# Row scatters before the first output, and the tables, first weights and last outputs moved, in a graph and expert kernel

## What was changed

All seven groups are scattered before output 0. Destinations are placed at slot 17 of a group's own count instead of 19, with the three routing steps in one slot. The early table is made in three slots after group 3, in the unused `xg`; the late table, before in expert steps 0 and 1, is made in pieces after steps 4 to 12. The weights of slots 0 and 1 are prepared in the graph stage's last slots. The x rows of group 6 go to `hbuf`, so their load waits for no ring buffer. The features are stored in two parts, group 0's first. The outputs of slots 54 and 55 go through the bias, the scaling and GpSimd by halves, and outputs 52 and 53 are scaled ahead of the gelus of steps 54 and 55.

```diff
 ROUTE_SLOT = 16
-PLACE_SLOT = 19
+PLACE_SLOT = 17
...
@@ -244,6 +243,9 @@
         steps_a = w2h[:, 0:cols_a * LO // 2].bitcast(BF16).rearrange("p (c j t) -> p c j t", j=LO, t=QUAD)
         steps_b = w1r[:, 0:cols_b * LO // 2].bitcast(BF16).rearrange("p (c j t) -> p c j t", j=LO, t=QUAD)
 
+        last_x = hbuf[:, :, :, :].rearrange("p b k n -> p (b k n)")[:, 0:GROUP * D].rearrange("p (j d) -> p j d", d=D)
+        assert GROUPS - RINGS == 2 and 2 * KH * TILE >= GROUP * D
...
         slot_f = view(at_cmp + 2 * SLOT_TILES * E, SLOT_TILES)
         same_e = view(at_cmp + 2 * SLOT_TILES * E + SLOT_TILES, SLOT_TILES)
+
+        table = xg[:, :, :, :].rearrange("p b h r -> p (b h r)")
+        early_a = table[:, 0:EARLY * E].rearrange("p (s e) -> p s e", e=E)
+        early_b = table[:, EARLY * E:2 * EARLY * E].rearrange("p (s e) -> p s e", e=E)
+        early_same = table[:, 2 * EARLY * E + EARLY:2 * EARLY * E + 2 * EARLY]
+        early_f = table[:, 2 * EARLY * E:2 * EARLY * E + EARLY]
 
         at_late = at_cmp + 2 * SLOT_TILES * E + 2 * SLOT_TILES
...
@@ -342,8 +348,9 @@
             sp.dma_start(routed[SPARE_AT:SPARE_AT + TILE, :].rearrange("(p h) r -> p h r", h=2), pad_rows[:]).then_inc(S["spare_sent"], 16)
 
             def load_x(g):
+                to = ring[g % RINGS][:, :, 0:D] if g + 1 < GROUPS else last_x
                 for rows, j, part in node_parts(x, GROUP * g, GROUP):
-                    sp.dma_start(ring[g % RINGS][0:rows, j, 0:D], part).then_inc(x_in[g % RINGS], 16)
+                    sp.dma_start(to[0:rows, j, :], part).then_inc(x_in[g % RINGS], 16)
 
...
             sp.wait_ge(S["feats_ready"], 1)
-            sp.dma_start(feat_dram.rearrange("r (h l) -> h r l", l=LO),
-                         fparts[:, :, :, :].rearrange("p q f l -> p (q f) l")).then_inc(S["feat_kept"], 16)
-            load_x(1)
+            kept = feat_dram.rearrange("r (h l) -> h r l", l=LO)
+            parts = fparts[:, :, :, :].rearrange("p q f l -> p (q f) l")
+            first = GROUP * P // LO
+            sp.dma_start(kept[0:first], parts[0:first]).then_inc(S["feat_kept"], 16)
             sp.wait_ge(S["feat_kept"], 16)
             sp.wait_ge(S["bias_moved"], 48)
             load_features(0)
+            sp.dma_start(kept[first:HI], parts[first:HI]).then_inc(S["feat_kept"], 16)
+            load_x(1)
+            sp.wait_ge(S["feat_kept"], 32)
             load_features(1)
             for g in range(2, RINGS):
                 load_x(g)
...
@@ -387,9 +398,12 @@
                     load_features(g + 2)
                 if 1 <= g <= E // 2:
                     load_w1(2 * g - 2, 2 * g)
-                if g >= 3 and g + 2 < GROUPS:
-                    sp.wait_ge(sent[g - 3], 32 * GROUP)
-                    load_x(g + 2)
+                if g == 2:
+                    sp.wait_ge(S["consts"], 1)
+                    load_x(GROUPS - 1)
+                if g == 3:
+                    sp.wait_ge(sent[0], 32 * GROUP)
+                    load_x(RINGS)
 
 
             def load_slot(s, b, n=TILE):
...
@@ -519,9 +534,8 @@
                             out=routed[:, :], out_offset=bass.IndirectOffsetOnAxis(dest[0:rows, g % RINGS, k, j:j + 1], 0),
                             in_=ring[g % RINGS][0:rows, j, :], in_offset=None).then_inc(sent[g % RINGS], 16)
 
-            for g in range(GROUPS - 2):
+            for g in range(GROUPS):
                 scatter(g)
...
@@ -550,18 +564,24 @@
                 q, count = store_of(t)
                 pool.wait_ge(x1_kept[q], count)
             pool.wait_ge(S["rows_zeroed"], 16)
-            for s in range(12):
-                send_y(s, s % 4, s % 8, s + 1, s // 2)
-                g, j = divmod(BETWEEN + s, GROUP)
-                if g < 2:
-                    scatter(GROUPS - 2 + g, j, j + 1)
-            for s in range(12, EARLY):
+            for s in range(EARLY):
                 send_y(s, s % 4, s % 8, s + 1, s // 2)
             with pool.Fori(0, SMALL) as i:
                 for q in range(8):
                     send_y(8 * i + EARLY + q, q % 4, (EARLY + q) % 8, 8 * i + EARLY + q + 1, 4 * i + EARLY // 2 + q // 2, rows_at(q, True))
-            for q in range(4):
+            for q in range(2):
                 send_y(SLOT_TILES - 4 + q, q, (SLOT_TILES - 4 + q) % 8, SLOT_TILES - 3 + q, (SLOT_TILES - 4 + q) // 2)
+            for q in (2, 3):
+                s = SLOT_TILES - 4 + q
+                pool.wait_ge(y_sent[q % 2], 32 * (s // 2))
+                before = pool.value_load(sent_before[0:1, s:s + 1], min_val=32, max_val=16 * SLOT_TILES)
+                pool.wait_ge(y_sent[1 - q % 2], before)
+                carry_waits(s + 1)
+                for h in range(2):
+                    pool.wait_ge(S["y_ready"], 2 * s + 1 + h)
+                    pool.indirect_dma_start(out=out[:, :], out_offset=bass.IndirectOffsetOnAxis(y_row[:, s % 8, h:h + 1], 0),
+                                            in_=ybuf[:, q, h, :], in_offset=None,
+                                            compute_op=ALU.add).then_inc(y_sent[q % 2], 16)
 
 
...
@@ -594,7 +614,19 @@
             act.activation(fw[:, 6, :], fw[:, 9, :], ACT.Sqrt).then_inc(S["sqrt_out"], 1)
 
 
+            def high_weights(s, b, e):
+                if later(s, 2):
+                    act.wait_ge(S["h_ps"], KH * (s - 1))
+                act.copy(w1cur[:, b, 0, :], w1r[:, bass.ds(e * EW, EW)]).then_inc(S["wcur_high"], 1)
+
             for slot in range(LAST_SLOT):
+                if slot == TILES + 2:
+                    act.wait_ge(S["early_table"], 1)
+                    act.wait_ge(S["w1_in"], 16 * E)
+                if slot in (TILES + 2, TILES + 4):
+                    s = (slot - TILES - 2) // 2
+                    e = act.value_load(slot_ei[0:1, s:s + 1], min_val=0, max_val=E - 1)
+                    high_weights(s, s, e)
                 if slot < TILES:
                     t = slot
                     act.wait_ge(S["hid_ps"], t + 1)
...
@@ -665,6 +692,8 @@
             def expert_step(s, q, to_come=4, late=False):
 
                 b, n = q % 2, rows_at(q, late)
+                if to_come <= 2:
+                    scale_y(s - 2, (q - 2) % 4)
                 gelu(s, b, 0, n)
                 gelu(s, b, 1, n)
                 high_h(s, b, n)
...
@@ -674,17 +703,12 @@
                 gelu(s, b, 3, n)
                 if to_come > 1 and later(s, 1):
                     tanh(s + 1, 1 - b)
-                if later(s, 2):
+                if to_come > 2 and later(s, 2):
                     scale_y(s - 2, (q - 2) % 4, rows_at(q - 2, late))
                 if to_come > 2:
                     e = act.value_load(slot_ei[0:1, bass.ds(s + 2, 1)], min_val=0, max_val=E - 1)
                     high_weights(s + 2, b, e)
 
...
@@ -698,8 +722,10 @@
                     expert_step(8 * i + 4 + q, q, late=True)
             for q in range(4):
                 expert_step(SLOT_TILES - 4 + q, q, to_come=4 - q)
-            scale_y(SLOT_TILES - 2, 2)
-            scale_y(SLOT_TILES - 1, 3)
+            for q in (2, 3):
+                for h in range(2):
+                    act.wait_ge(S["yb_half"], 2 * (q - 2) + h + 1)
+                    act.activation(ybuf[:, q, h, :], ybuf[:, q, h, :], ACT.Copy, scale=weight[:, q, h:h + 1]).then_inc(S["y_ready"], 1)
 
 
         @block.vector
...
@@ -888,13 +914,16 @@
                                            cum[:, k % 2, 4 - d:4 + E - d], ALU.add))
                 then(dve.tensor_scalar(jump[:], ntile[:], -float(TILE), float(REGION), ALU.mult, ALU.add))
 
-            def late_counts():
-
-                then(dve.tensor_tensor(jump[:], fill[:], regions[:], ALU.subtract))
-                for kind, most in ((0, P - 1), (1, TILE - 1)):
-                    then(dve.tensor_scalar(cnt_i[:], jump[:], float(most), None, ALU.add))
-                    then(dve.tensor_scalar(ntile_i[:], cnt_i[:], 8, None, ALU.logical_shift_right))
-                    then(dve.tensor_copy(kinds[:, kind * E:(kind + 1) * E], ntile_i[:]))
+            def late_counts(kind):
+
+                if kind == 0:
+                    then(dve.tensor_tensor(jump[:], fill[:], regions[:], ALU.subtract))
+                then(dve.tensor_scalar(cnt_i[:], jump[:], float(TILE - 1 if kind else P - 1), None, ALU.add))
+                then(dve.tensor_scalar(ntile_i[:], cnt_i[:], 8, None, ALU.logical_shift_right))
...
-                then(dve.tensor_tensor(cmp_b[:, 0:n, :], cmp_a[:, 0:n, :], jump[:, :].unsqueeze(1).to_broadcast(size), ALU.mult))
-                dve.tensor_scalar(slot_ei[:, first:end], slot_e[:, first:end], float(E - 1), None, ALU.min)
-                before_table(first, end)
...
-                then(dve.scalar_tensor_tensor(slot_f[:, 0:n], slot_no[:, 0:n], float(TILE), slot_f[:, 0:n], ALU.mult, ALU.add))
+                dve.tensor_reduce(slot_e[:, 0:EARLY], early_a, AX_X, ALU.add)
```

(152 more changed lines are left out.)

2 lines of the change are left out of this document (removed).

## What the kernel has to compute

```python
def reference(x, src, dst, node_vec, ...):          # x: 6250 x 256, dst: 100000
    # graph part, on LN(x)
    deg = zeros(6250).at[dst].add(1.0) / 6249       # degree of each node
    feats = concat([deg*W_deg + b_deg, bet*W_bet + b_bet, clo*W_clo + b_clo, eig*W_eig + b_eig])
    x = x + relu(feats @ W1 + b1) @ W2 + b2         # bet, clo, eig follow from deg and node_vec
    # experts: E = 8, K = 2, D = 256, H = 512
    xn = layernorm(x) * gamma + beta
    w = softmax(top2(xn @ Wr + br))
    for e in range(8):
        h = gelu(xn @ w1[e] + b1[e])
        x = x + (h @ w2[e] + b2[e]) * w[e]          # only for the two experts of the node
    return x
```

## Baseline

| | before |
|---|---|
| time, median of 3 (lowest to highest) | 581.52 us (580.76 to 582.16) |
| profiled execution: time, span | 579.6 us, 577.7 us |
| granted TensorE clock, mean of the span | 0.974 |
| TensorE matmul busy | 518.0 us, 90% |
| VectorE, ScalarE, GpSimd busy | 465.8, 394.7, 319.0 us |
| scatters into `routed` (L518) | 98, mean 1033 ns |
| output scatters (L545) | 108, mean 1721 ns |
| TensorE waiting for `xtl` of VectorE, 200 to 320 us | 5.3 us in 3 waits, longest 4.6 us |
| first expert matmul; last matmul begins | 210.08 us; 563.08 us |

### Profiler output for the unedited kernel

How to read it: one execution, slowest core, us unless ns; L and a number is a source line. 1 busy time by engine, 2 the same in 40 slices (tenths; PEclk the granted TensorE clock), 3 DMA queues, 4 the chain that set the end, 5 groups by cost and what they waited for, 6 DMA issues and landing times.

```text
span 577.7 us, 16081 instructions
## 1 busy us (share of the span) xinstructions
PE 518.0 (90%) x4773; PEld 488.8 (85%) x4774; DVE 465.8 (81%) x1205; ACT 394.7 (68%) x912; POOL 319.0 (55%) x304
## 2 busy tenths in 40 slices
PE   1779879999979986899999999999999999999990
PEld 1659875777767986899999999999999999999990
DVE  5999997677757878888888888888887887888860
ACT  3999602665645565587887887887877878878850
POOL 5000010047777771788888687545956645655565
PEclk9999889999997999799999999999999999999996
DMA  3930038358984482476565566543654553445534
GB/s 68 276 116 2 2 86 260 106 149 268 314 273 159 133 272 69 99 169 131 123 119 94 97 104 89 86 73 64 109 83 73 91 82 83 72 76 94 88 42 51
DMA packets 58190, 68.50 MB, mean 119 GB/s; under 512 B 12963, under 2 KB 44909, under 8 KB 58014
## 3 DMA queue, kind: packets, MB, share of 16 engines
q0 software_dynamic: 20736, 27.13, 26.9%
q1 hardware_dynamic: 37406, 40.78, 24.8%
HBM read 31.52 MB, written 36.34 MB: 117 GB/s over the span
## 4 chain that ended last, share of the span: by engine, by line
PE 61%; DVE 19%; issue 6%; POOL 5%; DMA 5%; ACT 1%; DVEq 1%; POOLq 0%; ACTq 0%; SPq 0%
PE bank L1257 9%; PE bank L1258 9%; PE bank L1259 9%; PE bank L1274 8%; PE bank L1275 8%; PE bank L1273 8%; DVE arena L732 6%; POOL routed L518 5%; PE bank L1244 4%; PE bank L1177 3%; DVE arena L736 2%; DMA arena<-in_x_dram 2%; DMA routed<-arena,dest 1%; DVE xtl L1019 1%; DMA arena<-in_dst_dram 1%
## 5 line engine op out<-in xcount | busy, mean ns | idle before, releaser
L545 POOL DMA_INDIRECT out_dram<-arena,y_row x108 | 185.9, 1721 | 31.1 <-issue 28.5
L649 ACT ACTIVATE hbuf<-bank,b1cur 128x256 f32<-128x256 f32 (+1 forms) x224 | 97.7, 463 | 71.8 <-PE bank L1259 67.7
L518 POOL DMA_INDIRECT routed<-arena,dest x98 | 101.2, 1033 | 75.3 <-DVE dest L870 45.7
L1257 PE MATMUL bank<-xth,w1cur 128*128 128x256 f32 (+1 forms) x448 | 128.7, 287 | 9.5 <-DVE xtl L1019 9.4
L1273 PE MATMUL bank<-w2h,hth 128*128 x432 | 125.8, 291 | 1.8 <-DVE htl L1030 1.8
L1259 PE MATMUL bank<-xth,w1cur 128*128 128x256 f32 (+1 forms) x448 | 127.2, 284 | 0.0
L1258 PE MATMUL bank<-xtl,w1cur 128*128 128x256 f32 (+1 forms) x448 | 127.1, 284 | 0.0
L1274 PE MATMUL bank<-w2l,hth 128*128 x432 | 121.3, 281 | 0.0
L1275 PE MATMUL bank<-w2h,htl 128*128 x432 | 121.3, 281 | 0.0
L1257 PEld LDWEIGHTS bank<-xth,w1cur 128*128 128x128 f32 x448 | 86.4, 193 | 12.1 <-DVE xtl L1019 5.7
L1258 PEld LDWEIGHTS bank<-xtl,w1cur 128*128 128x128 f32 x448 | 86.6, 193 | 0.0
(11 more groups left out here) (212 smaller groups left out, 910.8 us busy)
## 6 DMA issues: line engine op xcount, KB each, us to landing
xg<-routed SPq DMA_DIRECT2D x52, 259.0 KB, 2.9
arena<-in_x_dram SPq DMA_DIRECT2D x6, 896.0 KB, 7.3
w2l<-in_L_ffn_W_dram SPq DMA_DIRECT2D x1, 4096.0 KB, 19.0
w1r<-in_L_ffn_W_dram SPq DMA_DIRECT2D x8, 512.0 KB, 5.3
out_dram<-arena SPq DMA_DIRECT2D x7, 512.0 KB, 4.8
routed<-pad_rows SPq DMA_DIRECT2D x9, 259.0 KB, 3.8
out_dram<-arena SPq DMA_DIRECT2D x6, 384.0 KB, 3.0
out_dram<-arena,y_row POOLq DMA_INDIRECT x108
```

The source lines that it names most:

```text
L518: pool.indirect_dma_start(out=routed[:, :], out_offset=bass.IndirectOffsetOnAxis(dest[0:rows, g % RINGS, k, j:j + 1], 0), in_=ring[g % RIN ...
L545: pool.indirect_dma_start(out=out[:, :], out_offset=bass.IndirectOffsetOnAxis(y_row[:, row, h:h + 1], 0), in_=ybuf[:, q, h, :], in_offset= ...
L649: act.activation(hbuf[:, b, m, 0:n], bank[2 + 2 * b + m // 2][:, (m % 2) * TILE:(m % 2) * TILE + n], ACT.Gelu, bias=b1cur[:, b, m:m + 1]). ...
L1257: pe.matmul(o, w1cur[:, b, 0, cols], xth[:, b, k, 0:n], start=(k == 0), stop=False)
```

## Timing with the edit

New time over old: 1.020, so slower.

The change made the kernel slower: 593.53 us (median of 4, 588.49 to 594.82) against 581.14 us (median of 4, 579.25 to 582.16), a ratio of 1.020 with a 95% interval of 1.014 to 1.027. The profiled execution took 593.45 us, its span 591.4 us.

The account below looks back on a forecast made before the run. The prediction took GpSimd's queue of scatters and outputs, and TensorE in the expert stage, as the bounds. Gains of 1 + 0.8 + 3.5 = 5.3 us off 581.5 gave 576.2 us, range 571.5 to 580.

Parts of the forecast that it names:

- Routing in one slot and places two slots earlier: Graph stage: saves about 1.6 us, less than two slots, since the DVE work stays; expert stage starts that much earlier.
- the landing of 56 scatters: Start of expert stage: slot 0 needs 56 scatters landed, so the stage starts only about 1.6 us earlier.
- All scatters ahead of the first output: GpSimd's queue: 98 scatters put output 0 near 246 us; slot 4's buffer wait takes nearly all of 8 us, 1 us gained.
- Group 6's x without its wait: Graph stage's end: the first x tile of group 6 no longer waits 5.24 us for its load.
- The feature store in two parts: Front of the kernel: the split store gives about 0.8 us.
- Late table spread over later steps: First two expert steps: removes TensorE's 4.6 us stall and two or three us of smaller ones.
- Last outputs by halves: Kernel end: GpSimd's last issue moves from 570.2 to about 566.5 us, counted as 3.5 us.
- The rival named with 583 us: Early expert slots: outputs wait for landings, GpSimd never catches up, slot 4 stall 8 us and more; slower given 0.08.

## Afterwards

### Why the prediction was wrong

The forecast was 576.2 us, between 571.5 and 580; the kernel took 593.53 us against 581.14 us.

**The main cause is the routing put together in one slot with the places right behind it.** With this alone the kernel before took 598.70 us, 18.75 us more than without; the other parts of the change win some 6 us of it back. TensorE takes the places matmuls, which count where each row goes, in their turn among the graph matmuls. It now comes to those of a group about 3 us before VectorE has made the mask that they read: 18.1 us of waits in the change against 1.8 us before. Between 106 and 163 us the granted clock is lower (0.76 and 0.88 in two stretches that had 1.00), and after a stand four graph matmuls take 1.89 us instead of 1.03. The first expert matmul moved from 210.1 to 228.8 us. Giving TensorE 40 unused matmuls ahead of the places in the first five groups brought it back to 219.3 us and the time from 593.5 to 587.3 us, so about half of the delay was clock. The Trainium skill describes this in "TensorE: Matmul & The Clock Gate", section "HAM oscillation — how this bites in real kernels", of a wait on a DMA: the engine "re-throttles" and the next piece starts cold. Here the trace agrees for a wait on VectorE's mask: 3.11 us of standing, then 1.89 us for work of 1.03.

**The failed step: that with "Routing in one slot and places two slots earlier" the expert stage starts about 1.6 us earlier.** It started 18.7 us later. The forecast looked at the delay to the first destinations, and there it was right: from the first graph matmul to them it is 31.8 us, from 33.3. It then took the landing of 56 scatters for the gate of the expert stage, and put nothing for what stands behind the places in TensorE's queue. Those scatters were out at 193.5 us, against 193.0 before, so they did not set the start; the expert stage waited for the graph stage itself, whose last destinations came at 223.6 us, from 204.1. The three steps had stood in three slots, with VectorE's additions to x between them, and with the places at slot 19 the mask was there in time (waits of 0.4 us at most). Moving the places alone back to slot 19 left the expert stage 11 us late and the time at 592.3 us, because the 3 us of routing in one block on VectorE also hold up the additions that the next graph matmuls wait for (7.4 us in four waits). Both the spacing of the steps and their distance to the places were doing work.

**All scatters ahead of the first output: mechanism right, size wrong, and hidden in the measured kernel.** The forecast said that the addition of b2 for slot 4 would lose nearly all of an 8 us gain to a wait for output 0's buffer, free near 255 us, and counted 1 us gained. With the routing put back VectorE was ready for it at 246.4 us, 8.4 us sooner than before (254.8), but the buffer came free only at 260.6. That is a wait of 14.2 us; TensorE stood 13.9 us behind it and then worked at a granted clock of 0.51 from 265 to 270 us. The expert stage was 11 us longer than before, and the kernel took 588.3 us. The mis-sized term is the start of output 0, forecast near 246 us and measured at 253.9. Some 3 us of it lie ahead of the end of the 76th scatter (220.9 us, counted as 217.8), and 4.7 us in the last 22, which took 32.7 us and not 28. Taking outputs and scatters in turn again as well gave 578.9 us, so this order costs 9.4 us there (10.6 when each is taken against the runs of before beside it). In the kernel with the whole change the order costs under 1 us (593.5 against 592.7 us with it undone), since the late graph stage makes output 0 ready only at 243.8 us, when the scatters are nearly out. The two costs overlap and do not add.

**Group 6's x without its wait: right, and without effect on the start of the expert stage.** The wait of 5.24 us for the x load became 0.58 us. With routing and scatter order as before, the first expert matmul still came at 210.4 us, against 210.1 us. Before, TensorE stood 3.4 us behind that load. Now VectorE makes the early table at that point, and TensorE waits 2.4 us for one addition to x; a little later ScalarE makes the first expert weights (two casts of about 1 us), and TensorE waits 2.3 us for the ScalarE work behind them. How much of the gain each of the moved parts takes was not tried apart.

**The feature store in two parts, 0.8 us forecast: there where nothing hides it.** From the store to the load that reads it back it is 2.1 us, from 3.1, and TensorE's wait of 0.70 us for that load is gone. In the whole change the graph stage began at 87.15 us instead of 88.00, and so the first destinations came 2.4 us sooner, 0.8 by this and 1.6 by the routing. With the routing as before it began at 88.30 us, and the first destinations came at 121.65 us, against 121.33: TensorE came to the graph stage straight from a fixed row of unused matmuls, and no longer from the wait for the features.

**Late table spread over later steps: right in kind.** TensorE's 4.6 us wait for `xtl`, the low parts of the rows that VectorE makes, is gone; the longest is 1.1 us. But the waits of this kind still sum to 8.4 us, against 9.4, as more short ones come. The expert stage from first to last matmul is 3.4 us shorter with the whole change, and 3.0 us with routing and scatter order put back (there in an execution 4.4 us faster than that kernel's median), less than the 6.6 to 7.6 us assumed.

**Last outputs by halves: right, 2.6 us where 3.5 were forecast** (570.2 to 566.5 is 3.7; the sum has 3.5). From the start of the last matmul to the end of the last output issue it is 6.0 us, from 8.6. GpSimd's last four issues stand 1.86 to 1.93 us apart before and after, so what changed is when the first of them goes: from 1.4 us behind the start of the last matmul to 1.2 us ahead of it.

**The rival named with 583 us** was, on GpSimd, a queue of outputs that never catches up, with a stall of 8 us and more at slot 4. In the measured kernel that addition waited 0.9 us, and for VectorE itself; what cost the time was ahead of the expert stage. With the routing put back the stall was there, with 14.2 us, but for another reason: output 0 stood behind the scatters. No rival named the routing.

### What to carry to other kernels

Before a step is moved closer to its consumer, look at what is queued behind the consumer on its engine: a chain of dependent small operations that saves two slots of delay for one reader can stop everything behind another. The routing cut into pieces between VectorE's steady additions was worth 18.75 us here, and a wait of 3 us on TensorE once a group cost 4.3 to 5.4 us a group, because the clock fell with it (2.7 us with the clock held). When one part of a change is undone, expect another of its costs to come out from behind it, and test in pairs.

### What the runs showed that was not expected

- With the three routing steps left together and the places back at slot 19, one wait of 1.84 us in TensorE was followed by the lower of the clock's two levels (1.2 of 2.4 GHz). The first four graph matmuls after it still took 1.03 us; from 169.5 to 183.9 us they took 1.92 us each time, although TensorE was busy 12.16 and 13.38 us of two stretches of 14 us. The granted clock of a stretch, 0.63 and 0.64, tells more there than its busy time.
- The Trainium skill ("TensorE: Matmul & The Clock Gate", Part 1, section "What's actually happening") puts the penalty of the clock's ramp under 1% of a typical kernel's span. Here the matmuls that filled the waits won 6.2 us of 593.5, about 1%, and 9.5 us of the graph stage, because the fall came once a group.
- With the routing as before and all scatters first, the first 58 indirect scatters of 128 rows went out one in 1.28 us. The last 40, from 196 us on, took 1.43 us each on average, ten of them 1.44 to 1.84 us of busy time instead of 0.97. The expert stage's loads start at that time; whether they are the reason was not tried.
